# The start of a fused state-space and expert kernel rebuilt: smaller first load, convolution weights by halves, other places for gates, splits and loads

### Which function is being tuned?

```python
x_and_res = x @ in_proj_w.T
xi, res = jnp.split(x_and_res, [D_INNER], axis=-1)              # 256 wide each
xi = silu(causal_depthwise_conv(xi, conv_w, conv_b))            # 4 taps
A = -jnp.exp(A_log)
dt, Bm, Cm = jnp.split(xi @ x_proj_w.T, [64, 64 + 16], axis=-1)
delta = softplus(dt @ dt_proj_w.T + dt_proj_b)
# h = exp(delta * A) * h + delta * Bm * xi ; y = sum over 16 states of h * Cm
y = selective_scan(xi, delta, A, Bm, Cm, Dv)
y = y * silu(res)
return y @ out_proj_w.T
...
# experts: gelu(rms(x) @ Wg) * (rms(x) @ Wu) @ Wd for 8 experts, the two best of a router weighted
```

### Which lines change?

The first parameter load stops before `in_res` (430 columns instead of 1,134), the input's first chunk comes next, then the other parameters; `w_down` and chunks 2 and 3 of the input are loaded during step 4. TensorE multiplies tiles of ones 32 times before its first real work. The convolution weights are made, copied and used one half at a time, each half by one wide matmul. In the first chunk the order is: u, `low`, delta, and only then the gates (silu of `res`); `low` is copied, and the first relu and the first du are made, on VectorE. The rounded part of the up weights is made on GpSimd instead of ScalarE. Chunk 1's convolution of the first half of widths waits only for the first chunk's u. The numbers in `PLACES` are new for all engines. The diff, cut; of `PLACES` only the lines of the parts spoken of are shown.

```diff
--- before.py
+++ after.py
...
 PARAM_COLS = _n
-FIRST_COLS = AT["out_proj"][0]
+IN_COLS, FIRST_COLS = AT["in_res"][0], AT["out_proj"][0]
+WARM = 32
...
-        "pre 0": (0, 1.0127, 1.2152, 1.6203, 2.0253, 2.6329, 2.8354, 3.038, 3.2405),
-        "split": (0.2025, 0.4051, 0.6076, 0.8101, 1.4177, 1.8228, 2.2278, 2.4304),
+        "pre 0": (0, 0.6076, 0.8101, 2.2278, 2.4304, 2.6329, 2.8354, 3.6456, 3.8481),
+        "split": (0.2025, 0.4051, 1.0127, 1.2152, 1.4177, 1.6203, 1.8228, 2.0253),
-        "du 0": (18.6207, 19.1724),
+        "du 0": (0.2712, 19.9322),
+        "split": (18.4407, 18.5763, 18.7119, 18.8475, 18.9831, 19.1186, 19.2542, 19.3898),
-        "split": (0.1404, 0.2807, 0.4211, 0.5614, 0.7018, 0.8421, 0.9825, 1.1228),
+        "split": (0.1373, 0.2747, 0.5494, 0.6867, 0.824, 0.9614, 1.2361, 1.3734, 1.5107, 1.6481, 1.7854, 1.9227, 2.0601, 2.1974, 2.3348, 2.4721),
+        "first": (0.412, 1.0987),
...
-        pre_pe = Marks(sem("pre_pe"), "conv0 conv1 res0 res1 low dt0 dt1")
+        pre_pe = Marks(sem("pre_pe"), "conv0 conv1 res0 res1 low dt0 dt1", "conv0 conv1 low dt0 dt1 res0 res1")
-        pre_act = Marks(sem("pre_act"), "u0 u1 gate0 gate1 low abs0 relu0 abs1 relu1 exp0 one0 ln0 exp1 one1 ln1")
+        pre_act = Marks(sem("pre_act"), "u0 u1 gate0 gate1 low abs0 relu0 abs1 relu1 exp0 one0 ln0 exp1 one1 ln1",
+                        "u0 u1 abs0 exp0 one0 ln0 abs1 relu1 exp1 one1 ln1 gate0 gate1")
...
         def _(sp):
-            sp.dma_start(par[:, 0:FIRST_COLS], params[:, 0:FIRST_COLS]).then_inc(loaded_first, 16)
-            for c in range(CHUNKS):
+            def load_x(c):
                 b, t0 = tokens(c)
...
                              x_t[:, c * CHUNK:(c + 1) * CHUNK]).then_inc(loaded_x[c], 16)
-                if c == 0:
-                    sp.dma_start(par[:, FIRST_COLS:], params[:, FIRST_COLS:]).then_inc(loaded_rest, 16)
+            sp.dma_start(par[:, 0:IN_COLS], params[:, 0:IN_COLS]).then_inc(loaded_in, 16)
+            load_x(0)
+            sp.dma_start(par[:, IN_COLS:FIRST_COLS], params[:, IN_COLS:FIRST_COLS]).then_inc(loaded_first, 16)
+            sp.dma_start(par[:, FIRST_COLS:], params[:, FIRST_COLS:]).then_inc(loaded_rest, 16)
             sp.dma_start(w_loaded["wg"], w_gate).then_inc(loaded_gate, 16)
             sp.dma_start(w_loaded["wu"], w_up).then_inc(loaded_up, 16)
-            sp.dma_start(wd[:], w_down).then_inc(loaded_down, 16)
+            load_x(1)
...
                             pair(m, c_row, c_in, STATE, made)
+                if g == 4:
+                    load_x(2)
+                    load_x(3)
+                    sp.dma_start(wd[:], w_down).then_inc(loaded_down, 16)
                 if g % 2 == 0:
...
             def setup():
-                after(pe, setup_dve, 0, "diag")
+                pe.wait_ge(pool_ones, 1)
+                for _ in range(WARM):
+                    mm(ps_state[RING - 1][:, 0:P], ones[:, :], ones[:, :], start=True, stop=True)
+                pe.wait_ge(loaded_in, 16)
                 for h in range(HALVES):
-
-                    for k in range(TAPS):
-                        last = mm(block_of((ps_y, ps_acc)[h][:, :], k), in_x[:, h, :], conv_diag[:, h, k, :], start=True, stop=True)
-                    last.then_inc(setup_pe.sem, 1)
+                    after(pe, setup_dve, 0, f"diag{h}")
+                    mm((ps_y, ps_acc)[h][:, :], in_x[:, h, :], conv_diag[:, h, :, :], start=True, stop=True).then_inc(setup_pe.sem, 1)
...
                     return
+                if c == 0:
+                    k = (0, 1, 4, 5, 6, 2, 3)[k]
                 q = c % 2
...
                 if k < 2:
-                    if c == 0 and k == 0:
-                        after(pe, setup_act, 0, "conv1")
-                        after(pe, setup_dve, 0, "zero")
+                    if c == 0:
+                        pe.wait_ge(pool_zero, 1)
+                        after(pe, setup_act, 0, f"conv{k}")
                     if c and k == 0:
-                        after(pe, pre_act, c - 1, "relu1")
+                        after(pe, pre_act, c - 1, "relu1" if c > 1 else "u1")
                     if c > 2 and k == 0:
...
                 elif k == 4:
-                    after(pe, pre_act, c, "gate0" if c else "u1")
+                    if c:
+                        after(pe, pre_act, c, "gate0")
+                    else:
+                        pe.wait_ge(loaded_first, 16)
                     for h in range(HALVES):
+                        if c == 0:
+                            after(pe, pre_act, 0, f"u{h}")
                         last = mm(bank_[0:RANK + 2 * STATE, :], x_proj[:, h, :], u[:, q, h, :],
...
                     h = k - 5
-                    after(pe, pre_act, c, "low")
+                    low_made(pe, c)
                     last = mm(bank_[:, :], dt_proj[0:RANK, h * P:(h + 1) * P], low[0:RANK, :], start=True, stop=True)
...
                         after(pe, tail_dve, c - 1, "late")
+                    else:
+                        after(pe, pre_act, 0, "gate1")
                     for j in range(BLOCKS):
...
             def setup():
+                use(SILU)
+                for h in range(HALVES):
+                    after(act, setup_pe, 0, f"conv{h}")
+                    copy(setup_act, conv_proj[:, h, :, :], (ps_y, ps_acc)[h][:, :].rearrange("p (k d) -> p k d", k=TAPS))
+                act.wait_ge(loaded_in, 16)
+            def rates():
                 use(EXP_LN)
-                act.wait_ge(loaded_first, 16)
-                act.wait_ge(pool_const, 3)
                 do(setup_act, decay_rate[:, :, :], par_of("a_log").rearrange("p (h n) -> p h n", h=HALVES), ACT.Exp)
...
                 do(setup_act, l1_rate[:, :], par_of("l1_a_log")[0:STATE, :], ACT.Exp)
-                for h in range(HALVES):
-                    after(act, setup_pe, 0, f"conv{h}")
-                    copy(setup_act, conv_proj[:, h, :, :], (ps_y, ps_acc)[h][:, :].rearrange("p (k d) -> p k d", k=TAPS))
+                act.wait_ge(pool_const, 3)
+            def first_pre(k):
+                if k == 2:
+                    rates()
+                elif k in (3, 4):
+                    h = k - 3
+                    after(act, pre_pe, 0, f"dt{h}")
+                    do(pre_act, sp_abs[:, h, :], pre_bank(0, 5 + h)[:, :], ACT.Abs, bias=dt_b[:, h:h + 1])
+                    if h:
+                        do(pre_act, sp_relu[:, h, :], pre_bank(0, 5 + h)[:, :], ACT.Relu, bias=dt_b[:, h:h + 1])
+                    else:
+                        first_exp(h)
+                elif k == 5:
+                    first_exp(1)
+                elif k >= 7:
+                    use(SILU)
+                    after(act, pre_pe, 0, f"res{k - 7}")
+                    do(pre_act, res_gate[:, 0, k - 7, :], pre_bank(0, k - 5)[:, :], ACT.Silu)
+            def first_exp(h):
+                use(EXP_LN)
+                after(act, pre_act, 0, f"abs{h}")
+                if h:
+                    after(act, rest_dve, 0, "rest0")
+                    after(act, pre_act, 0, "ln0")
+                do(pre_act, sp_exp[:, :], sp_abs[:, h, :], ACT.Exp, scale=-1.0)
+                after(act, pre_act, 0, f"exp{h}")
+                do(pre_act, delta[:, 0, h, :], sp_exp[:, :], ACT.Identity, bias=1.0)
+                do(pre_act, sp_ln[:, h, :], sp_exp[:, :], ACT.Ln, bias=1.0)
...
                 q = c % 2
+                if c == 0 and k >= 2:
+                    first_pre(k)
+                    return
                 if k < 2:
...
                     if c >= 2 and k == 0:
-                        act.wait_ge(du_pool, HALVES * (c - 1))
+                        act.wait_ge(du_made, HALVES * (c - 1))
                         act.wait_ge(skip_pe, HALVES * (c - 1))
...
                         act.wait_ge(decay_act, UNITS * (c - 1))
-                        act.wait_ge(du_pool, HALVES * (c - 1))
+                        act.wait_ge(du_made, HALVES * (c - 1))
                     do(pre_act, delta[:, q, h, :], sp_exp[:, :], ACT.Identity, bias=1.0)
...
-                for kind, loaded in (("wg", loaded_gate), ("wu", loaded_up)):
-                    act.wait_ge(loaded, 16)
-                    nc.scalar.mul(w_in[kind][0][:, e, :], w_loaded[kind][:, e, :],
-                                  par_of("norm_w")[:, e:e + 1]).then_inc(split_act, 1)
+                act.wait_ge(loaded_rest, 16)
+                act.wait_ge(loaded_gate, 16)
+                nc.scalar.mul(w_in["wg"][0][:, e, :], w_loaded["wg"][:, e, :],
+                              par_of("norm_w")[:, e:e + 1]).then_inc(split_act, 1)
...
                     after(act, setup_dve, 0, "rate")
+                if g == 2:
+                    after(act, pre_act, 0, "relu1")
                 old = g - RING
...
         def _(pool):
+            nc.gpsimd.memset(ones[:, :], 1.0).then_inc(pool_ones, 1)
+            nc.gpsimd.memset(x_in[:, :, 0:TAPS - 1], 0.0).then_inc(pool_zero, 1)
```

(107 more changed lines are left out.)

### What did one profiled run look like?

The page is one execution under the profiler, slowest core; times in us unless marked ns, Lnnn a source line. Parts: engine busy times, 40 slices in busy tenths (PEclk is TensorE's granted clock), DMA queues, the critical chain, the costliest instruction groups (busy, mean ns, idle before and its releaser), DMA issues.

```text
span 459.1 us, 6017 instructions
## 1 busy us (share of the span) xinstructions
PE 395.4 (86%) x1680; PEld 239.9 (52%) x1680; DVE 385.0 (84%) x848; ACT 317.5 (69%) x529; POOL 258.0 (56%) x225
## 2 busy tenths in 40 slices
PE   3979987578485799999999899999859989989993
PEld 3433422143222467776454567774225766867972
DVE  4458999999899999999999999999998755655653
ACT  3698647339773866989798998985857588666123
POOL 0019999999999644585867489767984000000000
PEclk9989999999799799999999999999997999999998
DMA  8477598796386643553644754656730000000000
GB/s 281 188 221 289 203 333 293 270 312 248 122 294 226 205 162 111 203 195 144 222 176 166 213 190 155 213 180 198 257 137 1 1 1 1 1 1 24 1 0 23
DMA packets 22064, 74.18 MB, mean 162 GB/s; under 512 B 2320, under 2 KB 4368, under 8 KB 21648
## 3 DMA queue, kind: packets, MB, share of 16 engines
q1 hardware_dynamic: 22032, 73.82, 47.0%
HBM read 72.50 MB, written 1.31 MB: 161 GB/s over the span
## 4 chain that ended last, share of the span: by engine, by line
PE 46%; issue 17%; POOL 16%; DVE 11%; ACT 7%; DMA 2%; POOLq 0%; SPq 0%; DVEq 0%; ACTq 0%
PE ps_net L718 14%; PE ps_acc L764 10%; POOL drive L1022 9%; PE ps_y L626 8%; POOL product L1051 3%; ACT L782 3%; DVE ps_state L1155 3%; PE ps_state L718 2%; DMA b_row<-bc_dram 2%; PE ps_y L764 2%; PE ps_net L591 2%; POOL delta L995 1%; PE ps_tail L640 1%; DVE acc L1335 1%; ACT ps_state L869 1%
## 5 line engine op out<-in xcount | busy, mean ns | idle before, releaser
L1022 POOL TENSOR_TENSOR drive<-du,b_row 128x512 f32<-128x512 f32 x128 | 164.3, 1305 | 24.5 <-DVE ps_state L1155 20.4
L626 PE MATMUL ps_y<-product,par 128*128 128x512 f32 x256 | 130.8, 627 | 29.0 <-DVE product L1172 21.1
L869 ACT ACTIVATE ps_state<-delta,decay_rate 128x512 f32<-128x512 f32 x128 | 84.7, 683 | 44.2 <-DVE product L1172 40.7
L626 PEld LDWEIGHTS ps_y<-product,par 128*128 128x128 f32 x256 | 46.6, 197 | 82.3 <-DVE product L1172 33.8
L782 ACT ACT_TABLE_LOAD x65 | 83.4, 1283 | 1.9 <-PEq L1409 0.7
L1051 POOL TENSOR_TENSOR product<-drive,c_row 128x512 f32<-128x512 f32 x42 | 54.2, 1290 | 35.5 <-DVE drive L1155 30.4
L1172 DVE TENSOR_TENSOR product<-ps_state,c_row 128x512 f32<-128x512 f32 x86 | 57.6, 677 | 0.6 <-issue 0.3
L764 PEld LDWEIGHTS ps_acc<-wd,hidden 128*128 128x128 f32 x448 | 53.8, 192 | 7.4 <-issue 4.3
L1155 DVE TENSOR_TENSOR_SCAN ps_state<-ps_state,drive 128x512 f32<-128x512 f32 x46 | 55.0, 1216 | 0.8 <-ACT ps_state L869 0.7
L968 ACT ACTIVATE gelu<-ps_net 128x512 f32<-128x512 f32 (+1 forms) x58 | 33.0, 595 | 32.6 <-PE ps_net L718 31.8
L764 PE MATMUL ps_acc<-wd,hidden 128*128 128x128 f32 x448 | 55.0, 276 | 0.4 <-DVE hidden L1322 0.4
(11 more groups left out here) (194 smaller groups left out, 507.1 us busy)
## 6 DMA issues: line engine op xcount, KB each, us to landing
b_row<-bc_dram SPq DMA_DIRECT2D x64, 512.0 KB, 5.0
c_row<-bc_dram SPq DMA_DIRECT2D x64, 512.0 KB, 4.1
x_in<-x_t SPq DMA_DIRECT2D x4, 256.0 KB, 6.8
gelu<-w_gate SPq DMA_DIRECT2D x1, 1024.0 KB, 9.1
hidden<-w_up SPq DMA_DIRECT2D x1, 1024.0 KB, 10.9
wd<-w_down SPq DMA_DIRECT2D x1, 1024.0 KB, 12.8
out<-acc SPq DMA_DIRECT2D x4, 256.0 KB, 2.4
par<-params SPq DMA_DIRECT2D x1, 598.0 KB, 6.5
```

What stands on the lines that cost most here:

```text
L626: mm(ps_y[:, :], ident, product[:, g % PRODUCTS, :], start=False, stop=(n == STATE - 1)).then_inc(y_pe, 1)
L869: nc.scalar.activation(ps_state[g % RING][:, :], delta[:, c % 2, h, :], ACT.Exp, scale=decay_rate[:, h, n:n + 1]).then_inc(decay_act, 1)
L1022: nc.gpsimd.tensor_tensor(drive[:, g % DRIVES, :], du[:, h, :], b_row[:, m % ROWS, n % 2, :], ALU.mult).then_inc(drive_pool, 1)
```

### What were the times without the change?

| | before |
|---|---|
| median of the runs | 460.06 us |
| the profiled execution | 461.14 us |
| its span on the core | 459.1 us |
| TensorE, matmul | 395.4 us busy, 86% |
| VectorE | 385.0 us busy, 84% |
| ScalarE | 317.5 us busy, 69% |
| GpSimd | 258.0 us busy, 56% |
| VectorE, busy from 0 to 36.5 us | 17.5 us |
| table loads of ScalarE | 65, mean 1.283 us |

### What was expected?

From 60 us on VectorE and GpSimd were taken as the bound, with a serial chain ahead of the scans. The sum was 460.1 - 11.5 + 2 = 450.6, say 450.5 us, range 444 to 456.5.

### Did it help?

Run time went down by 0.83%.

The changed kernel takes 456.07 us (median of four runs, 454.45 to 458.96), the kernel before in the same measurement 460.73 us: a ratio of 0.9917, 95% interval 0.989 to 0.9944. It is faster by 0.8%, not by the 2.1% forecast. The profiled execution of after took 458.96 us, the slowest of its four, with a span of 457.0 us; the other three have spans of 452.3 to 454.2 us.

The account below looks back on a forecast made before the run.

Parts of the forecast that it names:

- the term of 11.5 us for an earlier first scan: Start of the scans: first scan near 24 to 26 us instead of 36.46, 11.5 us taken off the sum.
- the serial chain up to the low-rank copy: Ahead of the scans: parameters, convolution weights and first convolution sped up, so the copy starts near 16 instead of 23.29 us.
- the smaller load: First parameter load, 430 columns instead of 1,134: should save about 1 us.
- The warm TensorE: First convolution's passes, slow at first in the kernel before: warming should save about 2 us.
- VectorE is the limit next: Ahead of the first scan: 19.5 us of VectorE work from about 3.5 us, 1 to 3 idle; scan 10.5 to 12.5 earlier.
- The way to a slower kernel: GpSimd's splits stretch VectorE's, 60 to 335 us 3% less full (8 us), 4 lost at late gates: about 463 us.
- what shortens this chain should move nearly all behind it: Serial chain ahead of the scans: shortening it moves nearly everything later, if VectorE's own setup is done in time.
- The 2 us taken off for a rougher start of chunk 1 and table loads: Two more ScalarE table loads of 1.28, VectorE's added 2 us where unhidden, rougher chunk 1: about 2 us given back.

### Why was the prediction half right?

The direction was right, and 456.07 us lies in the range of 444 to 456.5, at its edge. The size was wrong: a gain of 9.6 us was forecast (460.1 to 450.5 us) and 4.7 us measured (460.73 to 456.07). Two things failed: the term of 11.5 us for an earlier first scan, which was 5.7, and the price of the new order behind the last scan, 4.6 us, for which the sum had no term of its own.

**The main cause of the measured outcome.** The scans start 5.7 us earlier (30.74 instead of 36.46 us), and the new order of the engines' work lets that through; neither part does it alone. The new prologue with the old order took 460.18 us, 0.9994 of the kernel before. The old prologue with the new order took 460.46 us, 1.0 of it. Together they give 0.9917 (0.989 to 0.9944), an interval apart from both.

**Right: the serial chain up to the low-rank copy.** I gave the smaller load 1 us (1.2 measured, 4.50 to 3.29), said the copy would start near 16 us, and it started at 15.14 instead of 23.29. The warm TensorE was given 2 us, in the convolution's passes. The sixteen passes did take 2.0 us less than before (7.11 us instead of 9.11), but without the warming matmuls they took 7.03, so the warming is not what brought that. Without it the first convolution started at 7.83 us, with it at 6.12 in the changed kernel and at 6.43 to 7.25 in four variants; the difference is in the making of its weights, 2.05 us for the first half without warming and 1.10 with it, but 1.75 and 2.05 in two of the variants that had it. The kernel without warming took 1.4 us longer by the medians, which is within the noise.

**Right: VectorE is the limit next. Wrong: by how much.** The step said 19.5 us of work from 3.5 us on, with 1 to 3 us idle, and so the first scan at 24 to 26 us, 10.5 to 12.5 us earlier. The first scan came at 30.74 us, 5.7 us earlier: 5 to 7 us of head start were not there. The work was 20.54 us, from 3.29 on, and the idle time about 6.9 us. So 4 to 6 us of the miss are idle time and 1 us is work; half of that 1 us is a count, as the kernel before had 18.02 us of work ahead of its first scan, not 17.5. Of the idle time, 3.9 us was one wait, for the parameters that now come in a third load (9.22 us), 1.9 us the wait for the low-rank product, 0.7 us two waits for ScalarE. Whether VectorE would have used an earlier third load, or would only have waited longer for the low-rank product, was not tried. In the work is a stretch beside GpSimd's first drives: the two products of the second delta took 1.64 us each there, where the same products of the first delta took 0.69. That is 1.9 us, but no part of the miss, as the kernel before paid the same (1.65 and 1.64 us). The Trainium skill, "GPSIMD Engine Reference", section "Specifications", says that GpSimd's SBUF interfaces are shared with VectorE and that VectorE's instructions with two SBUF inputs contend for them; the 1.64 against 0.69 us agree with that. The way to a slower kernel feared that GpSimd's splits would stretch VectorE's; eight in a row took 3.69 us instead of 3.27 before, 0.4 us.

**Wrong: "what shortens this chain should move nearly all behind it".** This chain ends in an engine that is full from there on, and an earlier end of it was not passed on whole. With eight splits of VectorE moved from ahead of the first scan to behind it, the first scan came 3.0 us earlier still, and no gain is shown (455.6 us, 0.9882 of the kernel before, with an interval of 0.9823 to 0.9942 that holds the 0.9917 of the change); the splits took 7.5 us in their new places instead of 3.69, so this was not a free move. With 2.4 us of the same splits' work left out instead, the first scan came only 1.4 us earlier, and the time fell to 453.44 us (0.984). And with the old order the 5.3 us of head start were gone by scan 24 (82.08 us against 82.02), 3.9 us of them in one wait for an exponential that stood on ScalarE behind the late gates and the start of chunk 1 (it ran at 39.80 us, with the new order at 37.03).

**The 2 us taken off for a rougher start of chunk 1 and table loads** were the wrong item with a size too small. There was one more table load, not two (66 against 65). In the new order the scans lose about 1.4 us of lead by scan 32. What costs is behind the last scan. From there to chunk 3's out-projection the new order takes 11.2 us (8.9 before), and from the out-projection to the end 100.5 us (98.3 before); the 100.5 to 100.6 us came back in all six profiled executions with that order, the 98.3 us in both with the old one. Together 4.6 us go back. The new order can earn them in between: with the old prologue it took 309.4 us from first to last scan, 6.1 less than before. In the profiled execution of the changed kernel it was 314.5 us, only 1.0 less; 3.7 us of this difference lie between scans 48 and 56, where TensorE's clock was low (last section). Only the way to a slower kernel had put a price on the new order, 8 us for a stretch from 60 to 335 us that would be 3% less full. VectorE was indeed busy 257.2 us there instead of 264.3, 2.6% less, and yet the last scan came 6.7 us earlier; part of its work had moved, and behind the last scan it is busy 66.9 us instead of 63.8.

**A reading of the traces that fell.** Chunk 2's normalisation stands on VectorE behind all scans of chunk 3, 8.8 us after its input was ready, and I took the start of the expert stage for what sets the end. With it moved ahead of the last eight scans the expert matmuls started 9 us earlier, and the kernel took 461.84 us. TensorE waited 4.89 us for a gelu with chunk 3's last products queued behind, and the out-projection came 14.3 us after the last scan. The end followed chunk 3's out-projection, not the first expert matmul.

**Left open.** Which of the moves in the new order brings the 2.3 us between chunk 3's out-projection and the end was not tried, nor which one makes the exponentials come in time; the experiments show only the order as a whole. The parts of the prologue other than the warming were not undone one by one, so their shares of the 4.6 us by which the first convolution starts earlier are read from the traces only.

### What carries over to other kernels?

Find the engine that is full behind a prologue and count its own waits and work ahead of its first real instruction. That sum, and not only the end of the serial chain, dates the start. Moving this engine's work to the other side of the start brought no gain clear of the noise here, and the moved work took twice as long beside GpSimd; leaving work out did bring one. A new order and an earlier start have to be judged together: in a kernel with fixed queues each was worth nothing here without the other. To see what sets the end, line up milestones over several variants and look for a stretch that stays constant; here chunk 3's out-projection to the end was 98.3 us in one order and 100.5 us in the other, whatever happened ahead of it.

### What did the runs show of the hardware?

TensorE's clock is the likely reason why the profiled execution of after (span 457.0 us) was longer than its other three (452.3 to 454.2 us), of which no trace was kept. Windows of after and, below, of the kernel with the splits moved (columns as in the window row of the result; the granted clock is the third number from the right):

```profile
130.00:135.00 5.00, 3.74 (x5) 1.21 (x6) 4.77 (x6) 1.30 (x2) 5.00 (x5) 0.54 0.83 258
135.00:140.00 5.00, 4.87 (x15) 2.03 (x14) 2.35 (x2) 1.25 (x2) 5.00 (x5) 0.78 0.32 126
```

```profile
130.00:135.00 5.00, 3.05 (x7) 0.96 (x8) 5.00 (x7) 1.37 (x3) 4.92 (x5) 1.00 0.84 271
135.00:140.00 5.00, 3.87 (x21) 2.57 (x21) 4.75 (x9) 1.88 (x3) 5.00 (x5) 1.00 0.36 132
140.00:145.00 5.00, 3.92 (x5) 1.33 (x6) 4.93 (x14) 3.08 (x10) 5.00 (x5) 0.56 0.59 210
```

In after a stretch near half the clock (0.54 is close to 1.2 of 2.4 GHz) fell on the matmuls of chunk 0's tail, and VectorE stood still for what came of them:

```profile
DVE l_drive L1328 <- ACT l_decay L820: 2.8, 1, 2.8
```

From scan 48 to scan 56 it took 23.3 us, the kernel with the splits moved 19.6. There the slow stretch came ten microseconds later (0.56), and VectorE stayed busy 4.93 of 5 us. The other kernels with the new order part in the same way: 19.6 us twice, where the clock stayed at its upper level from 130 to 140 us, and 22.1 and 23.3 us, where it fell at about 134 and 133 us. TensorE is busy 77.0 of the 100 us from 60 to 160, less than VectorE and GpSimd, and still a phase of a few microseconds at its lower level costs about 3 us or nothing, by what waits for it then. Ahead of this stretch in after stands a wait of 2.38 us of TensorE for VectorE (its last work ended at about 128.9 us); whether that made the clock fall was not tried.
